# Vision-tower kernel: token bias loaded as full rows, PSUM banks given out anew, and the instruction order of all four compute engines rewritten

**Profile.** One profiled execution on the slowest core, in us unless ns is written; L12 is line 12 of the kernel. 1 busy time (PEld: TensorE's weight loads), 2 busy tenths in 40 slices (PEclk: granted clock), 3 DMA queues, 4 the chain that ended last, 5 costly groups with the idle time before them and its releaser, 6 DMA issues.

```text
span 105.7 us, 2485 instructions; the slowest of 8 cores (101.8 to 105.7 us)
## 1 busy us (share of the span) xinstructions
PE 94.4 (89%) x949; PEld 87.6 (83%) x949; DVE 70.3 (66%) x221; ACT 48.4 (46%) x118; POOL 44.1 (42%) x54
## 2 busy tenths in 40 slices
PE   5997979399988999999999999989899999999840
PEld 5996969299987999996998899979799978786620
DVE  0047485668079938459575478999999884872880
ACT  0727452456286053965736422111539646594100
POOL 4000002060877919594629924899483430000000
PEclk9999999966999999999999999999999999999996
DMA  2999999899920000000000000000000000000284
GB/s 66 188 200 249 260 323 214 227 235 264 347 84 0 3 0 6 3 0 0 0 6 0 0 0 0 0 9 0 0 0 3 6 0 0 0 6 0 58 246 151
DMA packets 4955, 8.34 MB, mean 79 GB/s; under 512 B 480, under 2 KB 4064, under 8 KB 4944
## 3 DMA queue, kind: packets, MB, share of 16 engines
q1 hardware_dynamic: 4944, 8.20, 28.5%
HBM read 6.99 MB, written 1.20 MB: 77 GB/s over the span
## 4 chain that ended last, share of the span: by engine, by line
PE 39%; DMA 20%; DVE 17%; POOL 7%; ACT 5%; issue 4%; SPq 2%; DVEq 0%; ACTq 0%; POOLq 0%
PE bank L1026 35%; DMA x_raw<-in_x 20%; PE bank L1192 3%; POOL x_lo L381 3%; POOL rstd L389 2%; DVE h L863 2%; DVE st L707 2%; DVE spec_lo L730 2%; DVE h L766 2%; POOL slot_norm L429 2%; DVE x_lo L686 1%; ACT L581 1%; SPq L346 1%; SPq L353 1%; ACT x_hi L475 1%
## 5 line engine op out<-in xcount | busy, mean ns | idle before, releaser
L1026 PE MATMUL bank<-w_tok_hi,x_hi 128*98 128x192 f32 x96 | 24.3, 268 | 4.2 <-DVE x_lo L686 2.2
L1026 PE MATMUL bank<-w_tok_lo,x_hi 128*98 128x192 f32 x96 | 23.5, 260 | 0.0
L1026 PE MATMUL bank<-w_tok_hi,x_lo 128*98 128x192 f32 x96 | 23.5, 260 | 0.0
L1026 PEld LDWEIGHTS bank<-w_tok_hi,x_hi 128*98 128x98 f32 x96 | 16.0, 172 | 5.1 <-DVE x_lo L686 2.6
L1026 PEld LDWEIGHTS bank<-w_tok_lo,x_hi 128*98 128x98 f32 x96 | 15.9, 173 | 0.0
L1026 PEld LDWEIGHTS bank<-w_tok_hi,x_lo 128*98 128x98 f32 x96 | 15.9, 173 | 0.0
L1026 PE MATMUL bank<-w_tok_hi 128*98 128x192 f32 x97 | 15.6, 277 | 0.0
L389 POOL TENSOR_TENSOR rstd<-var,neg_halves 98x2 f32<-98x2 f32 (+1 forms) x7 | 5.2, 746 | 18.5 <-issue 15.9
L1026 PE MATMUL bank<-w_p,mix 96*98 96x192 f32 (+1 forms) x64 | 11.9, 328 | 0.5 <-DVE h L766 0.5
L1026 PEld LDWEIGHTS bank<-w_tok_hi 128*98 128x98 f32 x97 | 11.2, 164 | 0.9 <-issue 0.9
L413 POOL TENSOR_TENSOR u_spec<-v_own,v_cross 98x384 f32<-98x384 f32 x8 | 8.7, 1089 | 6.5 <-DVE v_own L752 3.7
(11 more groups left out here) (113 smaller groups left out, 210.2 us busy)
## 6 DMA issues: line engine op xcount, KB each, us to landing
x_raw<-in_x SPq DMA_DIRECT2D x5, 588.0 KB, 13.3
x_raw<-in_x SPq DMA_DIRECT2D x9, 196.0 KB, 6.6
out<-h SPq DMA_DIRECT2D x8, 147.0 KB
w_tok<-in_w_tok SPq DMA_DIRECT2D x3, 192.0 KB, 5.4
pack<-in_pack SPq DMA_DIRECT2D x1, 514.0 KB, 13.9
pack<-in_pack SPq DMA_DIRECT2D x1, 428.8 KB, 15.5
w_p<-in_w_p SPq DMA_DIRECT2D x1, 192.0 KB, 13.4
pack<-in_pack SPq DMA_DIRECT2D x1, 162.0 KB, 10.8
```

The source lines that it names most:

```text
L1026: return nc.tensor.matmul(dst, lhsT, rhs, start=start, stop=stop)
```

**Timings so far.**

| what | before |
|---|---|
| device time, median of 3 (lowest to highest) | 107.54 us (107.4 to 108.06) |
| the profiled execution's own time | 107.56 us |
| its span (slowest core, core 3) | 105.7 us |
| spans of the 8 cores | 101.8 to 105.7 us |
| busy: TensorE (PE) / VectorE (DVE) | 94.4 us (89%) / 70.3 us (66%) |
| busy: ScalarE (ACT) / GpSimd (POOL) | 48.4 us (46%) / 44.1 us (42%) |
| products with unread results on PE | 97 before the last stage, 15.6 us of (overlapping) busy time |

**Computes.**

```python
# x: (64, 224, 224, 3); patches of 16x16x3 -> 196 tokens of 768 values per image
h = einsum('bnd,de->bne', x, W_tok) + b_tok                       # 196 x 192 per image
# attention with a rolled softmax: 12 heads of 16
xl = layernorm(h)
z_star = softmax(einsum('bnc,ch->bhn', xl, W_A), axis=-1)         # over the 196 tokens
roll = z_star[:, :, (j - i) % N] / N                              # a circular correlation
out = einsum('bhij,bhjd->bhid', roll, heads_of(xl @ W_V))
h = h + out @ W_proj + b_proj
# soft mixture of experts: 8 experts, 4 slots each
X = l2_normalize(layernorm(h)); sp = l2_normalize(slot_params) * scale
logits = einsum('bmd,dnp->bmnp', X, sp)
D = softmax(logits over tokens); C = softmax(logits over the 32 slots)
H = gelu(einsum(einsum('bmd,bmnp->bnpd', X, D), W_down) + b_down)
h = h + einsum('bnpd,bmnp->bmd', H @ W_up + b_up, C)
```

**Change tried.** It does four things. The token bias comes from the host as 128 equal rows instead of one row that the transfer repeats. The banks: the token softmax (scores, turned softmax, coefficients) lies in bank 6 alone, the inverse moves from bank 0 to bank 7, and images 6 and 7 are both embedded in bank 0, so that `embed(7)` waits for `embedded(6)`; the inverse no longer waits for all embeddings, the projection waits for six. The second group's slot stage uses banks 6 and 0. The call lists of GpSimd, ScalarE, VectorE and TensorE are reordered; each call stays on its engine, and the 97 unread products of `keep_warm` are 97 again, in other places. `warm_up` goes from 12 products to 10, without the waits on the first image and weight split.

```diff
         bank = [ctx.enter_context(nc.psum_tensor(f"bank{i}", [128, 512], F32)) for i in range(8)]
         E = bank[0:2]
-        I, J = bank[0], bank[1]
+        J, I = bank[1], bank[7]
         A = bank[2:4]
         V = bank[4:6]
-        S = bank[6:8]
-        F = (A, S)
+        S = bank[6]
+        F = (A, (S, E[0]))
         Y = (V[0], V[1], I, J)
 
 
...
+        def embed_bank(n):
+
+            return E[n % 2] if n < IMAGES - 2 else E[0]
+
         def heads_of(n):
...
                 load_chunk(1, j)
-            sp.dma_start(b_tok[:, :],
-                         tok_b.rearrange("(o e) -> o e", o=1).to_broadcast([128, DIM])).then_inc(s_btok, 16)
+            sp.dma_start(b_tok[:, :], tok_b).then_inc(s_btok, 16)
             for j in range(NCH):
                 load_chunk(2, j)
...
+            patches_low(5)
             rstd(1)
-            patches_low(5)
             rstd(2)
-            value_weights_low()
             rstd(3)
             sums(1)
             sums(2)
             sums(3)
             rstd(4)
             rstd(5)
+            slot_roots()
             sums(4)
-            slot_roots()
             sums(5)
             rstd(6)
...
                 after(act, s_zn, k)
-                nc.scalar.activation(z_e[:, :], S[0][0:QH, 0:TOK], ACT.Exp, bias=z_m[:, 0:1],
+                nc.scalar.activation(z_e[:, :], S[0:QH, 0:TOK], ACT.Exp, bias=z_m[:, 0:1],
                                      accum_out=z_m[:, 1:2]).then_inc(s_zexp, 1)
...
             chunk_high(2, 2)
-            load_table(ACT.Exp, 0)
             patches_high(3)
             normed(0)
+            load_table(ACT.Exp, 0)
+            value_weights_high()
             patches_high(4)
-            value_weights_high()
             patches_high(5)
+            spectra_high(0)
             patches_high(6)
             patches_high(7)
             normed(1)
             normed(2)
-            spectra_high(0)
+            normed(3)
             spectra_high(1)
...
+            values_out(4)
             coefs(0)
-            values_out(4)
+            values_out(5)
             spectra_high(7)
-            values_out(5)
             values_out(6)
...
             mixed_sine(6)
+            mixed_sine(7)
             unit(0)
             unit(1)
-            mixed_sine(7)
             unit(2)
+            unit(3)
             turned_units(0)
-            unit(3)
             turned_units(1)
-            unit(4)
             turned_units(2)
             turned_units(3)
+            unit(4)
...
             combine_exp(1)
             load_table(ACT.Gelu, 1)
+            slots_out(1)
             gelu(0)
             combine_out(0)
-            slots_out(1)
+            gelu(1)
+            y_out(0)
             combine_out(1)
-            y_out(0)
-            gelu(1)
             y_out(1)
...
-                nc.vector.tensor_tensor(h[:, n, :, :], halves_of(E[n % 2], HALF, DIM),
+                nc.vector.tensor_tensor(h[:, n, :, :], halves_of(embed_bank(n), HALF, DIM),
...
+            spectra_low(4)
             head_max(0)
-            spectra_low(4)
...
             own_products(0)
+            spectra_low(7)
             own_products(1)
-            spectra_low(7)
             own_products(2)
             mixed_sums(0)
             head_max(1)
             head_norm(1)
+            own_products(3)
+            mixed_sums(1)
             residual(0)
-            own_products(3)
+            own_products(4)
+            mixed_sums(2)
             stats2(0)
-            mixed_sums(1)
-            own_products(4)
+            residual(1)
             own_products(5)
-            mixed_sums(2)
-            residual(1)
+            mixed_sums(3)
             stats2(1)
+            residual(2)
             moments2(0)
-            mixed_sums(3)
+            mixed_sums(4)
             own_products(6)
-            residual(2)
+            residual(3)
+            stats2(2)
+            mixed_sums(5)
             own_products(7)
-            mixed_sums(4)
-            stats2(2)
-            residual(3)
+            residual(4)
             stats2(3)
-            mixed_sums(5)
+            stats2(4)
+            mixed_sums(6)
+            moments2(1)
+            residual(5)
             unit_scale(0)
-            residual(4)
-            moments2(1)
-            mixed_sums(6)
-            stats2(4)
-            residual(5)
+            stats2(5)
+            mixed_sums(7)
             moments2(2)
-            stats2(5)
+            residual(6)
             unit_scale(1)
-            mixed_sums(7)
-            residual(6)
+            stats2(6)
             moments2(3)
-            stats2(6)
-            unit_scale(2)
             moments2(4)
             residual(7)
+            unit_scale(2)
+            stats2(7)
             unit_scale(3)
-            stats2(7)
             unit_scale(4)
             moments2(5)
             unit(5)
             unit(6)
             unit_scale(5)
             unit(7)
+            slot_max(0)
             combine_sub(0)
-            slot_max(0)
+            slot_max(1)
             slot_recip(0)
-            slot_max(1)
             combine_sub(1)
             slots_normed(0)
             combine_norm(0)
@@ -1058,7 +1061,7 @@
...
             def embed(n):
                 low_after(pe, n)
-                after(pe, s_h, n - 1)
+                after(pe, s_h, n - 1 if n < IMAGES - 1 else n)
...
-                        last = mm(S[0][0:HALF, m * QH:(m + 1) * QH], headb[:, c, m, :], z_t[:, c, :],
+                        last = mm(S[0:HALF, m * QH:(m + 1) * QH], headb[:, c, m, :], z_t[:, c, :],
                                   start=(c == 0), stop=(c == 1))
...
-            warm_up(8)
+            warm_up(5)
             pe.wait_ge(s_wtok[0], 16)
-            warm_up(2)
-            pe.wait_ge(s_xc[0][0], 16)
-            warm_up(1)
-            pe.wait_ge(s_whi, 1)
             warm_up(1)
             first_chunk(0)
+            warm_up(2)
             first_chunk(1)
+            warm_up(2)
             first_chunk(2)
             embed_chunk(1, 0)
             embed_chunk(1, 1)
@@ -1300,15 +1301,15 @@
             embed_chunk(2, 1)
             embed_chunk(2, 2)
             embed(3)
+            forward(0)
             embed(4)
             embed(5)
-            forward(0)
             embed(6)
             forward(1)
             forward(2)
             values(0)
+            forward(3)
             values(1)
-            forward(3)
             embed(7)
             values(2)
             values(3)
@@ -1319,81 +1320,79 @@
             turn_soft(0)
             forward(6)
             head_coefs(0)
+            values(5)
             forward(7)
-            values(5)
...
+            keep_warm(3, before_combine=True)
             inverse(0)
-            keep_warm(1, before_combine=True)
+            keep_warm(2, before_combine=True)
             head_tokens(1)
-            keep_warm(6, before_combine=True)
+            keep_warm(4, before_combine=True)
             project(0)
-            keep_warm(4, before_combine=True)
             turn_soft(1)
             inverse(1)
             head_coefs(1)
-            keep_warm(5, before_combine=True)
+            keep_warm(4, before_combine=True)
             inverse(2)
+            project(1)
+            keep_warm(4, before_combine=True)
+            inverse(3)
+            keep_warm(2, before_combine=True)
+            project(2)
+            inverse(4)
             keep_warm(1, before_combine=True)
-            project(1)
-            keep_warm(3, before_combine=True)
-            inverse(3)
-            keep_warm(3, before_combine=True)
-            project(2)
+            project(3)
             keep_warm(2, before_combine=True)
-            inverse(4)
-            keep_warm(2, before_combine=True)
-            project(3)
             inverse(5)
-            keep_warm(1, before_combine=True)
             project(4)
             keep_warm(1, before_combine=True)
             inverse(6)
-            keep_warm(1, before_combine=True)
+            keep_warm(9, before_combine=True)
             project(5)
+            keep_warm(3, before_combine=True)
+            inverse(7)
             keep_warm(2, before_combine=True)
-            inverse(7)
+            project(6)
             keep_warm(3, before_combine=True)
-            project(6)
-            keep_warm(1, before_combine=True)
             turn_units(0)
-            keep_warm(5, before_combine=True)
+            keep_warm(7, before_combine=True)
+            project(7)
             turn_units(1)
-            keep_warm(2, before_combine=True)
-            project(7)
-            keep_warm(11, before_combine=True)
+            keep_warm(10, before_combine=True)
             turn_units(2)
             turn_units(3)
-            keep_warm(10, before_combine=True)
+            keep_warm(9, before_combine=True)
             logits(0)
+            keep_warm(3, before_combine=True)
             turn_units(4)
```

(96 more changed lines are left out.)

**Forecast.** Bounds: transfers to 30 us, TensorE to 57, VectorE to about 80, then a chain across all engines in the slot stage. Savings 0.5 + 0.3 = 0.8 us off 107.54 us gave 106.8 us, range 105.8 to 108.1 us.

**Effect.** Run time went down by 5.1%.

The changed kernel takes 102.75 us (median of 4 runs, lowest 101.88) against 107.47 us before; the ratio is 0.949, with a 95% interval of 0.938 to 0.960. So it is 5.1% faster. The median holds two slow runs, of 103.47 us and, with one die at a lower clock, of 111.59 us; the ratio leaves them out, and the other two took 101.88 and 102.02 us. The profiled run took 101.88 us, with a span of 100.1 us on its slowest core (105.7 us before). The eight cores now lie between 98.8 and 100.1 us; before they lay between 101.8 and 105.7 us.

The account below looks back on a forecast made before the run.

Parts of the forecast that it names:

- The bias rows move the same 96 KB and land while images are still loading, so they should give nothing: Image loading at the start: 128 bias rows instead of one repeated row save 0 us.
- The banks should give nothing: Bank waits: those loosened or added are for embeddings long done, so 0 us.
- 0 to 0.3 us in the embedding stretch, where a product starts every 0.085 us without a gap: Embedding on TensorE: order leaves the number of products unchanged; 0 to 0.3 us for earlier `forward` and `sums`.
- 0.3 us in the mixing, where VectorE is full: Mixing: VectorE is busy 4.82 us of 5 with unchanged operations; new order closes only small gaps, saving 0.3 us.
- 0.5 us at the end, from the earlier gelu of the second group: Slot stage: second gelu starts about 1 us earlier; saves the 0.43 us wait amid the outputs, with 0.1 us beside it.
- The way to the slower side (108.8 us), `mixed_sine(7)` ahead of `unit(0)`: End of mixing: ScalarE idles, units and turned units come over 1 us late; 108.8 us; slower by over 1%: chance 0.20.

**Why the prediction was right or wrong.**

It forecast 106.8 us, with 105.8 to 108.1 us as its range; the time was 102.75 us. It leaned to faster (0.37 for faster by over 1%, 0.43 for within 1%), but forecast a saving of 0.7 us where 4.7 us came. The measured outcome has two causes of about the same size: the bias laid out as full rows, 2.35 us (2.5%) by itself, and the new order of the lists, 2.5% by itself with the banks. The forecast gave the first of them nothing and the second 0.8 us, its 0 to 0.3 us for the embedding stretch left out of the sum.

**"The bias rows move the same 96 KB and land while images are still loading, so they should give nothing": wrong, and this is the step that failed.** The term stood at 0 us and measured 2.35 us: with the bias rows alone the kernel took 104.54 us, against 106.89 us before on the same chip. With one row again in the changed kernel it took 104.37 us, a ratio to before of 0.975, where the whole change has 0.949. What the forecast left out is how long the transfer's 128 packets of 768 bytes hold the DMA engines, and with them the loads beside it. On cores 1, 5 and 7 before, these packets took 0.14 to 0.26 us each in the mean, on cores 0, 4 and 6 0.04 us. Between 10 and 12 us the whole traffic of the first three fell to 47 to 68 GB/s, where the other three moved 290 to 329 GB/s, and their last image was cast at 28.45 to 30.24 us instead of 26.35 to 26.73 us. Nor is the bias always in time: on core 5 VectorE stood 2.3 us for it, after the change 1.2 us. The time is that of the slowest core, so a delay that makes three to seven cores of eight slow, others each time, is paid in every run. The clue was in the profile before: eight cores with the same work had spans from 101.8 to 105.7 us, and the trace of core 5 shows the hole. The prediction reasoned from the slowest core's rows alone.

**"The banks should give nothing": right.** Rows and banks with the old lists took 104.61 us, the rows alone 104.54 us.

**"0 to 0.3 us in the embedding stretch, where a product starts every 0.085 us without a gap": wrong.** The window that the forecast read, 35 to 40 us, has no gap. The two before it have: on the same core, 3, TensorE was busy for only 4.50 and 4.59 us of 5, with 0.75 us between two starts at 28.79 us and 0.66 us at 33.43 us, where 0.09 us is usual.

```profile
30.00:35.00 5.00, 4.59 (x52) 4.42 (x51) 4.75 (x13) 3.40 (x6) 3.88 (x6) 1.00 0.04 13
```

With the new lists up to the last values, on top of bias rows and banks, the kernel fell from 104.61 to 102.87 us, and the stretch from the last image's cast to the last values from 27.95 to 26.29 us. It took all four lists: TensorE's alone made 106.43 us (before: 107.81 us on that chip, so 1% less, where the old lists give 2% less), the others' alone 112.3 us.

**"0.3 us in the mixing, where VectorE is full": right in mechanism, too small in size.** From the second coefficients to the last residual it took 18.58 us before and 17.29 us after. The windows of exactly this stretch and the next (to the second logits), before on core 3 and after on core 0 (length; busy PE, PEld, DVE, ACT, POOL; clock; DMA):

```profile
63.85:82.42 18.57, 17.52 (x147) 17.13 (x147) 17.08 (x69) 7.19 (x20) 12.56 (x13) 1.00 0.01 2
82.42:89.41 6.99, 6.99 (x91) 5.91 (x90) 5.34 (x23) 3.74 (x10) 1.89 (x2) 1.00 0.01 2
```

```profile
59.02:76.31 17.29, 17.29 (x149) 17.12 (x149) 16.41 (x68) 5.53 (x16) 11.27 (x12) 1.00 0.01 2
76.31:83.88 7.57, 7.57 (x97) 6.60 (x96) 5.58 (x25) 5.61 (x15) 2.63 (x3) 1.00 0.01 2
```

VectorE's idle time there fell from 1.49 to 0.88 us, twice what was forecast, and 0.67 us of its work left the stretch, which the forecast had held to be the same. Behind the last residual the way to the second logits grew from 6.99 to 7.57 us: 0.7 us net for both. VectorE has 0.24 us more work there and ScalarE 1.87 us more, of which 1.66 us came out of the mixing; that this makes the way longer is likely but not shown.

**"0.5 us at the end, from the earlier gelu of the second group": right on the calls, wrong on what the end waits for.** That gelu moved from 2.70 to 0.72 us behind the first group's. But the first output hung on the first group's blocks: from the second logits to the first output it took 8.89 us before and 8.84 us after. From the first gelu to the first output it did fall, from 3.86 to 3.60 us, but that gelu, now behind `slots_out(1)`, came 0.21 us later after the second logits. The wait in the midst of the outputs shrank from 0.43 to 0.21 us: 0.27 us in all.

**The way to the slower side (108.8 us), `mixed_sine(7)` ahead of `unit(0)`: it happened, at a lower price.** ScalarE waited 2.74 us for TensorE ahead of that copy, and `unit(0)` started 3.80 us ahead of the last residual (76.31 - 72.51), where it had been 7.06 us before (82.42 - 75.36). I argue that this is part of the 0.57 us given back ahead of the second logits; no run put it back alone.

**What to carry to other kernels.**

Look at all cores before pricing a change in the loads: where equal cores have unequal spans, take the GB/s of each in windows of 2 us and find the hole. Try a small constant that goes to all partitions laid out in full rows in memory, rather than let the transfer repeat one row, when it runs among large loads. One full window does not show that TensorE has no holes in a stretch: look at the windows beside it and at the times between starts, and move a call into a hole only together with the calls that feed it and that it feeds on the other engines.

**What the runs showed of the hardware.**

- A transfer of 96 KB that reads one row of 768 bytes 128 times pulled the traffic of its core down to 46 to 73 GB/s for 2 us, on 7 of the 16 cores in the two profiled runs that had it. On the 48 cores in the six profiled runs that read 128 rows, none was below 261 GB/s in that window. On the two hit cores whose windows are shown the DMA engines were still 70 and 73% busy, with 0.19 and 0.23 us for a packet instead of 0.08 us. It is its own packets that are slow: on the 7 cores the times of its 128 packets add up to 18.0 to 33.7 us of engine time, on cores 2 and 3 of the kernel before 8.2 and 12.9 us, on the other seven 4.6 to 4.9 us, and on the 48 cores with 128 rows 4.7 to 7.7 us. The Trainium skill, "DMA: Bandwidth & Descriptors", section "Rules for kernel authors", says that the size of the outermost dimension (not counting sizes of 1) sets how many DMA engines a transfer gets, and that a leading repeat of few copies can confine it to few. Here that dimension is the 128 partitions either way, and the trace of core 5 agrees that the load was spread: its rows took 21.0 us of engine time in a window of 2 us, more than ten engines at once. So it is not a matter of too few engines. Whether the one address or the form of the transfer with its repeat makes the packets slow was not separated, and why some cores of a run are hit and others not stays open.
- Before, cores 2 and 3 were late too (last cast at 29.7 and 30.0 us) with less of a hole at 10 to 12 us: 224 and 226 GB/s. From 18 to 20 us they moved 234 and 219 GB/s, where the other six moved 291 to 324. No run here settles why. With the bias rows alone one core of eight still cast its last image at 27.61 us, so the rows do not take away every difference between cores.
- In the kernel before, the late images also cost clock. On core 5, TensorE had no product from 20 to 22 us, and then the granted clock fell to its lower level, 1.2 of 2.4 GHz (columns: PE, PEld, DVE, ACT, POOL, clock, DMA share, GB/s):

```profile
20.00:22.00 2.00, 0.00 (x0) 0.00 (x0) 1.38 (x3) 0.59 (x1) 0.00 (x0) 0.93 1.02 321
22.00:24.00 2.00, 1.94 (x11) 1.94 (x12) 1.97 (x10) 1.89 (x3) 0.83 (x2) 0.50 0.97 261
```

  Four cores of the kernel before fell so in the first 30 us (1, 3, 5 and 7). With the bias rows alone, and with the same warm-up products, none did. With one row again in the changed kernel, four cores had the hole and none fell in that time, so the hole does not always cost clock.
